# Order of ScalarE's and VectorE's evictions in a fused graph block: h and h1 alternate, h1 is split ahead of V's stage, the rests of turned h are made behind V's

**Trace summary.** How to read it: one execution, slowest core, us unless ns; L and a number is a source line. 1 busy time by engine, 2 the same in 40 slices (tenths; PEclk the granted TensorE clock), 3 DMA queues, 4 the chain that set the end, 5 groups by cost and what they waited for, 6 DMA issues and landing times.

```text
span 818.0 us, 12521 instructions
## 1 busy us (share of the span) xinstructions
PE 791.8 (97%) x3740; PEld 650.3 (79%) x3740; DVE 606.2 (74%) x1606; ACT 473.8 (58%) x946; POOL 211.8 (26%) x265
## 2 busy tenths in 40 slices
PE   8998999999999999999999999999999999999995
PEld 8886787878788787878878787887878788787884
DVE  4826768687786868788686878868687886868676
ACT  4755555746655574665556565555656565565452
POOL 1000050232405023230602323060332306033433
PEclk9999999999999999999999999999999999999998
DMA  8203316043252504225250422525042252504202
GB/s 283 52 1 67 89 37 170 6 114 87 51 154 39 166 6 120 79 51 154 42 164 8 118 79 51 154 43 162 10 123 73 51 154 45 160 12 117 79 0 105
DMA packets 66099, 71.05 MB, mean 87 GB/s; under 512 B 7328, under 2 KB 40352, under 8 KB 66080
## 3 DMA queue, kind: packets, MB, share of 16 engines
q1 hardware_dynamic: 65792, 70.28, 32.5%
q10 hardware_dynamic: 288, 0.52, 0.2%
HBM read 38.27 MB, written 16.78 MB: 67 GB/s over the span
## 4 chain that ended last, share of the span: by engine, by line
PE 66%; DVE 23%; ACT 4%; issue 4%; SPq 1%; DMA 0%; DVEq 0%; POOL 0%; POOLq 0%
PE gram L284 21%; PE ring L284 15%; PE ring L345 11%; PE ring L347 5%; DVE h1s_lo L968 4%; PE gram L345 4%; PE gram L347 4%; DVE turns L827 3%; DVE v_lo L802 3%; DVE kernels L896 2%; DVE kernels L867 2%; ACT kernels L662 2%; DVE adj_raw L862 2%; PE gram L375 2%; PE gram L430 2%
## 5 line engine op out<-in xcount | busy, mean ns | idle before, releaser
L284 PE MATMUL gram<-turns 128*128 128x512 f32 x512 | 160.5, 389 | 0.0
L577 ACT ACTIVATE turns<-ring 128x512 fp32r<-128x512 f32 x102 | 60.9, 598 | 140.9 <-PE ring L347 131.0
L284 PEld LDWEIGHTS gram<-turns 128*128 128x128 f32 x512 | 96.1, 188 | 19.9
L284 PE MATMUL ring<-w_vo_hi,turns 128*128 128x512 f32 x256 | 104.1, 406 | 0.0
L1191 POOL TENSOR_SCALAR c_less_mean<-c_sum_x 128x4 f32<-128x4 f32 x15 | 3.6, 242 | 385.5 <-ACT x_in L614 348.1
L284 PE MATMUL ring<-w_vo_half,turns 128*128 128x512 f32 x256 | 100.4, 392 | 0.0
L284 PE MATMUL ring<-w_vo_lo,turns 128*128 128x512 f32 x256 | 100.3, 392 | 0.0
L284 PE MATMUL gram<-y_low,turns 128*128 128x512 f32 x256 | 99.6, 389 | 0.0
L1204 POOL TENSOR_TENSOR x<-x,bias_b 128x512 f32<-128x512 f32 x60 | 86.0, 1463 | 4.4 <-DVE c_fac_l L888 4.4
L802 DVE TENSOR_TENSOR y_low<-ring,turns 128x512 fp32r<-128x512 f32 x102 | 68.6, 685 | 19.0 <-ACT turns L577 16.9
L637 ACT ACTIVATE q_sb<-gram 128x512 f32<-128x512 f32 x64 | 38.1, 598 | 57.9 <-PE gram L284 57.8
(11 more groups left out here) (222 smaller groups left out, 1792.3 us busy)
## 6 DMA issues: line engine op xcount, KB each, us to landing
x_in<-in_x SPq DMA_DIRECT2D x68, 256.0 KB, 4.5
turns<-x_in SPq DMA_DIRECT2D x240, 64.0 KB, 2.1
x<-in_x SPq DMA_DIRECT2D x60, 256.0 KB, 5.6
out<-x SPq DMA_DIRECT2D x58, 256.0 KB, 2.1
kernels<-in_w_lang_t SPq DMA_DIRECT2D x2, 512.0 KB, 4.5
x<-in_w_grav_t SPq DMA_DIRECT2D x2, 512.0 KB, 6.9
x_in<-in_w_v SPq DMA_DIRECT2D x1, 1024.0 KB, 9.9
q_sb<-in_w_o_t SPq DMA_DIRECT2D x1, 1024.0 KB, 11.9
```

The lines of the kernel that those rows point to most:

```text
L284: mm = pe.matmul(dst, lhs(a, t), rhs(b, t), start=(t == 0 and (a, b) == passes[0]), stop=(t == terms - 1 and (a, b) == passes[-1]))
L577: act.activation(dst, src, ACT.Copy).then_inc(S[done], 1)
```

**Starting point.**

| what | value |
|---|---|
| time, median of 3 runs | 820.46 us (819.71 to 820.99) |
| the profiled execution's own time / its span | 819.7 us / 818.0 us |
| TensorE (PE) busy | 791.8 us, 97% |
| VectorE (DVE) / ScalarE (ACT) / GpSimd (POOL) busy | 74% / 58% / 26% |
| granted TensorE clock, whole span | 0.995 |
| granted TensorE clock, 83 to 88 us | 0.66 |
| granted TensorE clock, 127.2 to 132.2 and 174.9 to 179.8 us | 1.00 |

**Reference program.**

```python
h = jnp.maximum(_layernorm(x, axis=-1), 0.0)
x = x + _L0_gnn_ref(h, adj, W_lang, W_grav, W_V, W_O, gate_logit, log_sigma)
h = jnp.maximum(_layernorm(x, axis=-1), 0.0)
x = x + _L1_gnn_ref(h, adj, adj, bias)        # (adj * adj)^T h + bias

# _L0_gnn_ref
z_l, z_g, v = h @ W_lang.T, h @ W_grav.T, h @ W_V.T
zn  = z_l / norm(z_l)
A_l = relu(zn @ zn.T) * not_eye
A_g = exp(-max(sq + sq.T - 2 z_g @ z_g.T, 0) / (2 sigma^2)) * not_eye
K   = w_l * row_normalised(A_l * adj) + (1 - w_l) * row_normalised(A_g * adj)
out = (K @ v) @ W_O.T
```

**Modification.** No arithmetic changes. In each later pair, ScalarE takes the second layer's `h1` quarters between those of the next pair's `h`, and VectorE splits all four `h1` quarters between the turned blocks, ahead of the diagonals of the Gram products; before, two of the four were split behind them. VectorE makes the rest of V's third quarter ahead of `twice_rest` of the first half, and `twice_rest` of the second half follows V's last quarter and the closing addition (`finish`); ScalarE halves the fourth quarter of the turned h behind V's last quarter. `turn_k` and a spare PSUM bank wait on the distance step (`y_lin`) in place of the rests of turned h (`hT_lo`).

In the first pair, ScalarE sums, squares and normalises the second pair's x between the quarters of `w_vo` (before: behind them and behind the copies of the Gram products), and VectorE turns its blocks ahead of the last `w_vo` rest. Ahead of the first pair, the turning of h on TensorE moves before the last rows of `a_grav` into other banks, the mirroring of `a_grav` moves between the first projections, TensorE makes 8 warm matmuls (before 7) ahead of the wait for the identity, and several waits and evictions change places to suit.

```diff
@@ -54,7 +54,7 @@
-        Y_SPARE = {("yl_lo", 3): (gram[1][1], ("hT_lo", DC, 0, DC)),
+        Y_SPARE = {("yl_lo", 3): (gram[1][1], ("y_lin", GP, -1, GP)),
                    ("yg_lo", 3): (gram[1][1], ("yl_lo", DC, 0, DC))}
@@ -166,7 +166,8 @@
         turned_bank = [ring[0][:], ring[1][:], ring[2][:], flat(rows)]
-        low_banks = [(ring[0][:], ring[1][:]), (ring[2][:], flat(rows))]
+        low_banks = [(ring[0][:], ring[1][:]), (GRAMS[0], GRAMS[2])]
+        first_turned = [ring[2][:], flat(rows), ring[0][:], ring[1][:]]
@@ -175,7 +176,7 @@
-        WARM = 7
+        WARM = 8
         LAST = PAIRS - 1
@@ -320,7 +321,10 @@
                 pe.wait_ge(S[f"a_{KIND[kind]}_hi"], DC)
-                pe.wait_ge(S["wn_g_lo"], 4 if kind == G else 2)
+                if kind == G:
+                    pe.wait_ge(S["a_g_lo"], 3)
+                else:
+                    pe.wait_ge(S["wn_g_lo"], 2)
                 for j in range(1, DC):
@@ -340,6 +344,11 @@
                         after(pe, "hT_hi", DC, p, DC)
+                    if kind == L and isinstance(p, int) and p == 0:
+
+                        pe.wait_ge(S["hT_lo"], (3, 4, 4, 4)[j])
+                        if j == 3:
+                            pe.wait_ge(S["a_g_lo"], DC)
                     a_hi, a_lo = a_form[kind]
@@ -424,7 +433,7 @@
                     after(pe, "k_ready", GP, q, b + 1)
-                    after(pe, "hT_lo", DC, q + 1, DC)
+                    after(pe, "y_lin", GP, q, GP)
                     for m in range(NC):
@@ -468,11 +477,12 @@
                     project_y(p, par, L, (0, 1))
-                    pe.wait_ge(S["a_g_low"], DC - 1)
+                    form_low(G)
                     project_y(p, par, L, (2, 3))
...
                     pe.wait_ge(S["a_g_lo"], DC)
+                    pe.wait_ge(S["a_g_low"], DC - 1)
                     pe.wait_ge(S["a_g_twice"], DC - 1)
@@ -530,10 +540,10 @@
-            pe.wait_ge(S["c_ident"], 2)
             pe.wait_ge(S["c_ones"], 3)
...
                 pe.matmul(turned_bank[3], ones_r[:], ones_r[:, 0:1].to_broadcast([P, D]), start=True, stop=True)
+            pe.wait_ge(S["c_ident"], 2)
             for j in range(DC):
@@ -541,21 +551,23 @@
             form_rows(L, 2)
+            form_rows(L, 3)
             turn_weights(G, 2)
             turn_weights(G, 3)
-            form_rows(L, 3)
             form_rows(G, 0)
...
             form_rows(G, 2)
+            pe.wait_ge(S["h_ready"], C)
+            for j in range(DC):
+                if j < 2:
+                    pe.wait_ge(S["wn_g_lo"], j + 3)
+                else:
+                    pe.wait_ge(S["a_l_low"], DC - 1)
+                for c in range(C):
+                    mm = pe.transpose(first_turned[j][:, c * P:(c + 1) * P], h[:, c, j * P:(j + 1) * P], ident[:])
+                mm.then_inc(S["mm_t"], 1)
             form_rows(G, 3)
-            for j in range(DC):
-                pe.wait_ge(S["h_ready"], C)
-                pe.wait_ge(S["a_g_lo"], j + 1)
-                for c in range(C):
-                    mm = pe.transpose(GRAMS[j][:, c * P:(c + 1) * P], h[:, c, j * P:(j + 1) * P], ident[:])
-                mm.then_inc(S["mm_t"], 1)
-            form_low(G)
             pe.wait_ge(S["c_ones"], 3)
@@ -612,6 +624,8 @@
+
+            def sum_deviations(p):
                 after(act, "x_mean", 1, p - 1, 1)
@@ -697,32 +711,37 @@
             turned_weights_hi(L)
-            turned_weights_hi(G)
+            turned_weights_hi(G, (0, 1))
             form_hi(L, range(DC))
+            turned_weights_hi(G, (2, 3))
+            raw_hi(wv_s, raw_v, "ld_wv", "c_wv_hi", (0, 1))
             normalise_h(0)
-            raw_hi(wv_s, raw_v, "ld_wv", "c_wv_hi", (0, 1))
             form_low(L)
+            halve_first(lambda j: first_turned[j])
             raw_hi(wv_s, raw_v, "ld_wv", "c_wv_hi", (2, 3))
             form_hi(G, range(DC))
-            halve_first(lambda j: GRAMS[j])
-            form_low(G)
...
                     raw_hi(wo_s, raw_o, "ld_wo", "c_wo_hi", (j,))
+                    if j == 1:
+                        form_low(G)
                 split_y(0, 0, G, range(DC))
...
                 act.activation(scal[:, SIGMA:SIGMA + 1], scal[:, LSIG:LSIG + 1], ACT.Exp).then_inc(S["c_exp"], 1)
+                act.wait_ge(S["c_wv_lo"], DC)
+                sum_x_next(1)
                 for j in range(DC):
+                    if j == 1:
+                        sum_deviations(1)
+                    if j == 3:
+                        normalise_h(1)
                     act.wait_ge(S["mm_wvo"], j + 1)
...
                     act.activation(w_vo[2][:, j, :], ring_bank("x1_ready", j), ACT.Copy, scale=0.5).then_inc(S["c_vo_half"], 1)
-                act.wait_ge(S["c_wv_lo"], DC)
-                sum_x_next(1)
                 copy_q(0, range(C))
-                normalise_h(1)
@@ -741,15 +760,17 @@
                     sum_x_next(p + 1)
+                    sum_deviations(p + 1)
                     copy_q(p, (0,))
                     normalise_h(p + 1, (0, 1))
+                    normalise_h1(p - 1, (0,))
                     copy_q(p, (1,))
-                    normalise_h(p + 1, (2, 3))
-                    normalise_h1(p - 1, (0,))
+                    normalise_h(p + 1, (2,))
+                    normalise_h1(p - 1, (1,))
+                    normalise_h(p + 1, (3,))
                     copy_q(p, (2,))
-                    normalise_h1(p - 1, (1, 2))
+                    normalise_h1(p - 1, (2, 3))
                     copy_q(p, (3,))
-                    normalise_h1(p - 1, (3,))
                 split_hi(p, "mm_v", "v_lo", v[0], "v_hi", (0,))
@@ -759,8 +780,9 @@
                 split_hi(p, "mm_v", "v_lo", v[0], "v_hi", (2,))
-                halve(p + 1, 1 - par, (2, 3))
+                halve(p + 1, 1 - par, (2,))
                 split_hi(p, "mm_v", "v_lo", v[0], "v_hi", (3,))
+                halve(p + 1, 1 - par, (3,))
@@ -1030,36 +1052,38 @@
-            dve.sem_inc(S["out_ready"], C)
-            for c in range(C):
-                dve.sem_inc(S[f"st_out_{c}"], 16)
             dve.memset(ones[:], 1.0).then_inc(S["c_ones"], 1)
...
             dve.tensor_copy(ones_r[:], ones[:]).then_inc(S["c_ones"], 1)
+            dve.sem_inc(S["out_ready"], C)
+            for c in range(C):
+                dve.sem_inc(S[f"st_out_{c}"], 16)
             turned_weights_lo(L)
             turned_weights_lo(G, (0, 1))
-            load_statistics()
+            load_statistics((0, 1, 2))
+            form_lo(L, (0, 1))
+            load_statistics((3,))
+            form_lo(L, (2, 3))
             mean_variance(0, st0, mv0, "stat0", "var0")
-            form_lo(L, range(DC))
+            turned_weights_lo(G, (2,))
             shift(0, mv0, rs0, nm0, "rstd0", "norm0")
-            turned_weights_lo(G, (2, 3))
+            turned_weights_lo(G, (3,))
             form_twice(L)
...
             raw_lo(wv_s, raw_v, "c_wv_hi", "c_wv_lo", (0, 1))
+            twice_rest_first(lambda j: first_turned[j])
             form_lo(G, range(DC))
-            twice_rest_first(lambda j: GRAMS[j])
-            raw_lo(wv_s, raw_v, "c_wv_hi", "c_wv_lo", (2,))
...
                 w_o_lo = lambda j: raw_lo(wo_s, raw_o, "c_wo_hi", "c_wo_lo", (j,))
-                split_y(0, 0, L, (0,))
+                split_y(0, 0, L, (0, 1))
+                form_twice(G)
+                split_y(0, 0, L, (2,))
+                raw_lo(wv_s, raw_v, "c_wv_hi", "c_wv_lo", (2,))
+                split_y(0, 0, L, (3,))
                 raw_lo(wv_s, raw_v, "c_wv_hi", "c_wv_lo", (3,))
-                split_y(0, 0, L, (1,))
                 w_o_lo(0)
-                split_y(0, 0, L, (2,))
-                form_twice(G)
-                split_y(0, 0, L, (3,))
                 w_o_lo(1)
@@ -1073,9 +1097,10 @@
                 for j in range(DC):
+                    if j == 3:
+                        turn_blocks(1)
                     dve.wait_ge(S["c_vo_half"], j + 1)
                     rest_lo(w_vo[1][:, j, :], ring_bank("x1_ready", j), w_vo[0][:, j, :], "c_vo_lo")
-                turn_blocks(1)
                 dve.wait_ge(S["c_mask"], 2)
@@ -1100,26 +1125,28 @@
                     shift(q, mv1, rs1, nm1, "rstd1", "norm1")
-                    turn_blocks(p + 1)
-                    split_h1(q, (0, 1))
+                    turn_blocks(p + 1, (0, 1))
+                    split_h1(q, (0,))
+                    turn_blocks(p + 1, (2,))
+                    split_h1(q, (1,))
+                    turn_blocks(p + 1, (3,))
+                    split_h1(q, (2, 3))
                 diagonals(p, 0)
...
                 mask_cosine(p, 1)
-                if not first:
-                    split_h1(q, (2, 3))
                 split_lo(p, "v_hi", "v_lo", v, "v_lo", (0,))
...
                 factor_l(p)
+                split_lo(p, "v_hi", "v_lo", v, "v_lo", (2,))
                 twice_rest(p + 1, 1 - par, (0, 1))
```

(11 more changed lines are left out.)

**Predicted.** TensorE was taken to set the end, with its standstills as the reachable time: 16.8 (second layer) + 5.0 (second pair) + 1.0 (prologue) = 22.8 us gave 797.7 us, stated as 798.5 for some return; range 794 to 807.

**Effect.** The edit saved 3.1% of the run time.

The changed kernel takes 794.89 us (794.70 to 795.03), the one before 820.39 us in the same series: ratio 0.969, 95% interval 0.967 to 0.971. The profiled execution took 794.7 us, its span is 792.9 us (before 818.0 us).

A forecast was written before the change was run, and what follows sets the result against it.

The forecast's parts named there:

- this term: Second layer's 16 matmuls in 14 pairs: about 1.25 us lost per pair to late banks; gain 14 x 1.2 = 16.8 us.
- The step to the second pair: From pair 0 to pair 1: TensorE's waits shrink by 2.4 + 1.1 us, the clock gives about 1.5; 5.0 us.
- The wait that had to stay: At the second pair's projection: TensorE still waits 1.3 us, as the projection needs V's last rest.
- The clock's part: Behind the wait at the second pair, where the clock was 0.66: about 1.5 us gained, an estimate.
- The prologue: Ahead of the first pair: some short waits between the forms and the turned h go, about 1 us.
- The feared return: Next pair's start: closing rests delay y rests 1.2 us, near turn_k's need; at worst about 824 us, chance 0.03 slower.
- The allowance of 0.8 us: Next pair's y rests, delayed 1.2 us: some gain may return, so 798.5 us was said instead of 797.7.

**Why the prediction was right, and which of its terms was mis-sized.**

**The main cause.** 17.5 of the 25.1 us of the span come from the second layer's 16 matmuls in 14 pairs. Before, TensorE waited there for PSUM banks that VectorE had not yet read: 4.91 us passed for what now takes 3.67, and a pair lasts 46.36 us instead of 47.60. With the two orders of VectorE's and ScalarE's work put back, and nothing else, a pair lasted 47.60 us again and the kernel took 813.7 us. The forecast put this term at 14 x 1.2 = 16.8 us, from the starts of matmuls and not from the list of waits, which showed 0.6 us a pair: half of the loss.

**What the forecast did not see.** It priced the two moves (the h1 splits, the rests of turned h) together, with V's fourth rest 1.4 us earlier, and the trace agrees with 1.41 us; it did not ask whether one of them would do. One of them nearly does: with only the h1 order put back the kernel took 795.5 us, with only the rests' order put back 799.2 us, with both 813.7 us; a steady pair lasted 0.05, 0.17 and 1.24 us longer. V's fourth rest begins 2.23 us after the second layer's first matmul with neither move, 1.04 with the rests' order alone, 1.15 with the h1 order alone, and 0.83 with both, where ScalarE's rounding of V's last quarter sets it; TensorE asks for the bank about 1.8 us after that matmul, and the rest takes 0.7. Each move alone gains 1.1 to 1.2 us, and about 1.1 was needed. ScalarE's alternation of h and h1, the change's first item, was worth, together with the earlier splits and beside the other move, 0.05 us a pair, 0.6 us by the medians, of runs whose times overlap (794.76 to 796.25 without it, 794.70 to 795.03 with it).

**The step to the second pair.** Forecast 3.5 us from the wait and 1.5 from the clock; the traces show 3.45 and 1.60. The wait that had to stay, for V's last rounding and rest, is 1.5 us (forecast 1.3). With the second pair's h put back behind the weights the kernel took 797.95 us and the projection began 2.58 us later, so most of the 3.45 us is the earlier h. The clock's part came back in one execution of that kernel (800.0 us) and hardly in two others (796.8 us).

**The prologue was mis-sized.** Forecast 1 us, measured 2.47. The forecast spoke of some short waits there, and the list of TensorE's waits before has 0.5, 0.3 and 0.3 us between the forms and the turned h. These are gone, and more than that was lost beside them. By starts: the first rows of the form `a_lang` begin 0.57 us earlier (7.62 instead of 8.19 us), from there to the first rows of `a_grav` the work takes 9.42 instead of 10.08 us, and the rest, with the mirroring of `a_grav` counted at its new place, gains 1.24. Which of the prologue's reorderings gave which part was not separated by a run. Nor is 2.47 us exact: in the three kernels with one or both of the two orders put back, whose work up to `w_vo` is that of the changed kernel, `w_vo` begins at 39.47 to 39.52 us instead of 39.89.

**The feared return did not come.** The rests of turned h now stand between the closing additions and the next pair's first y rests, which begin 3.85 us after the projection (173.66 less 169.81) instead of 2.65. The kernels' turning still never waited, and a pair's gain was the full loss. The allowance of 0.8 us for it and the 1.5 us of the prologue make 2.3 of the 3.6 us that separate the forecast of 798.5 us from 794.9; another 0.7 lies in the steady pairs (17.5 us instead of 16.8).

**How the page reads now.** The chain that ended last, before and then after:

```profile
PE 66%; DVE 23%; ACT 4%; issue 4%; SPq 1%; DMA 0%; DVEq 0%; POOL 0%; POOLq 0%
```

```profile
PE 96%; DVE 2%; ACT 1%; issue 0%; DVEq 0%; POOL 0%; POOLq 0%
```

VectorE's 23% were not 23% to win: 3.1% came off the time. Another reordering of VectorE's steady work has next to nothing left: in a steady pair the starts of two 128x512 matmuls in a row now lie at most 0.32 us apart, where the usual step is 0.23 and the longest before was 0.99, and between the 16 matmuls of the second layer no gap is left.

The Trainium skill (Perfetto Trace Analysis, Optimization Strategy) says that the same gap, repeated on the engine that should be saturated, can mean too few buffers for the next tile. The trace agrees on the place, two late PSUM banks in each of 14 pairs; what closed the gap here was no further bank but an earlier reader of the ring's three.

**What to carry to other kernels.**

Price a stall by the starts of successive instructions on the bounding engine, everywhere and not only where it is largest: the list of waits showed half of it in the steady pairs and less than half in the prologue. When two moves free the same resource, ask how much earlier it is needed and what the next limit behind it is; their gains don't add up beyond that, and undoing them one at a time makes each look nearly worthless (here 0.05 and 0.17 us a pair, against 1.24 together). Put work that nobody awaits soon (here the rests of the next pair's operand) behind the reads that release a buffer.

**What the runs showed of the hardware.**

The loss of TensorE's clock behind an idle stretch is not the same in every execution of one kernel. With the second pair's h put back behind the weights, two executions took 796.8 us at a mean granted clock of 0.997 and 0.998, one 799.1 us at 0.995 and one 800.0 us at 0.994; in the last, the only one of them with a trace, the clock was 0.50 from the end of the idle 2.7 us (79.57 us) until after 85.5 us. With the order of the rests of turned h put back, where the idle time is 1.8 us, the profiled execution took 797.5 us at 0.998 and kept 1.00 behind it, and another took 800.2 us at 0.994; where that one lost it no trace shows. Idle time of 1.5 us, in the changed kernel, left the clock at 1.00 in the profile, and its four executions lie within 0.33 us. So the shorter wait came with the full clock. The scatter is not the clock's alone: with the order of h and h1 put back, behind the same 1.5 us, four executions spread over 1.5 us (794.76 to 796.25) at mean clocks of 0.997 and 0.998.

The Trainium skill (TensorE: Matmul & The Clock Gate, Part 1) gives the gate two ratios, half and full, and says that the moment of the transition to full varies from run to run. The windows of 0.50 and 1.00 agree with the two ratios. The spread of 3.25 us between executions is about something else, whether the clock falls and for how long.
